# Last attention: one unit in four turned by TensorE, three by VectorE and DMA, with the value products split in two

**Profiler page.** One profiled execution on the slowest core, in us unless ns is written; L12 is line 12 of the kernel. 1 busy time (PEld: TensorE's weight loads), 2 busy tenths in 40 slices (PEclk: granted clock), 3 DMA queues, 4 the chain that ended last, 5 costly groups with the idle time before them and its releaser, 6 DMA issues. The chain is left out here.

```text
span 3139.0 us, 34101 instructions
## 1 busy us (share of the span) xinstructions
PE 2490.7 (79%) x11904; PEld 1299.3 (41%) x11904; DVE 1881.6 (60%) x4079; ACT 1112.5 (35%) x2015; POOL 790.0 (25%) x494
## 2 busy tenths in 40 slices
PE   6889953856878698688799778789878888987885
PEld 2333321324455345344444434354534444454443
DVE  5677741146866671677584377768247766626665
ACT  1434411212423351444352144435134444414442
POOL 1004444420000240233241033324013323302331
PEclk8999966875969799999999889999989889999997
DMA  7411054853100201255500245530025551013553
GB/s 233 114 28 29 14 149 143 284 196 114 61 7 14 88 1 68 67 134 132 129 35 7 82 108 134 129 114 7 30 80 135 133 121 69 8 68 81 134 133 90
DMA packets 113976, 290.52 MB, mean 93 GB/s; under 512 B 37222, under 2 KB 57318, under 8 KB 107786
## 3 DMA queue, kind: packets, MB, share of 16 engines
q1 hardware_dynamic: 93210, 243.85, 26.8%
q10 hardware_dynamic: 13424, 35.94, 5.1%
q0 software_dynamic: 7168, 8.50, 0.9%
HBM read 119.81 MB, written 29.74 MB: 48 GB/s over the span
## 5 line engine op out<-in xcount | busy, mean ns | idle before, releaser
L820 POOL TENSOR_SCALAR pbuf<-pbuf,recip 128x1024 f32<-128x1024 f32 x128 | 364.7, 2849 | 1122.4 <-DVE recip L740 1122.4
L681 PE MATMUL ps<-kH,qT 64*128 64x512 f32 x1024 | 308.4, 729 | 168.4 <-ACT pbuf L780 165.6
L780 ACT ACTIVATE pbuf<-ps,least 128x1024 f32<-128x1024 f32 x256 | 283.6, 1111 | 436.4 <-DVE least L733 261.9
L733 DVE CUSTOM_DVE_ANT_0 ps<-ps,mask 128x1024 f32<-128x1024 f32 x256 | 307.2, 1242 | 114.0 <-PE ps L681 113.3
L587 POOL TENSOR_SCALAR pbuf<-pbuf,recip 128x512 f32<-128x512 f32 x128 | 200.4, 1577 | 448.6 <-DVE recip L508 448.6
L746 DVE STREAM_TRANSPOSE pbuf<-pbuf 128x2048 f32<-128x2048 f32 x128 | 295.5, 2309 | 0.4
L695 PE MATMUL ps<-work,vh 128*64 128x256 f32 x2048 | 235.2, 382 | 2.3 <-ACT wide L792 2.3
L558 ACT ACTIVATE pbuf<-ps,least 128x512 f32<-128x512 f32 x256 | 172.7, 686 | 158.0 <-DVE least L498 157.8
L681 PEld LDWEIGHTS ps<-kH,qT 64*128 64x128 f32 x1024 | 103.4, 218 | 299.6 <-ACT pbuf L780 213.5
L1465 ACT ACTIVATE early<-ps 128x1536 f32<-128x1536 f32 x86 | 123.9, 1441 | 199.9 <-PE ps L1298 199.9
L695 PEld LDWEIGHTS ps<-work,vh 128*64 128x64 f32 x2048 | 143.2, 137 | 110.2 <-issue 47.2
(11 more groups left out here) (343 smaller groups left out, 3983.4 us busy)
## 6 DMA issues: line engine op xcount, KB each, us to landing
work<-pbuf SPq DMA_DIRECT2D x768, 128.0 KB, 3.8
work<-pbuf ACTq DMA_DIRECT2D x256, 128.0 KB, 4.1
early<-in_L_wgu SPq DMA_DIRECT2D x24, 768.0 KB, 6.6
expert_rows<-zero_rows SPq DMA_DIRECT2D x16, 1024.0 KB, 11.4
yg<-expert_rows SPq DMA_DIRECT2D x16, 1024.0 KB, 6.1
early<-in_L_wd SPq DMA_DIRECT2D x24, 384.0 KB, 7.6
arena<-in_L_wo SPq DMA_DIRECT2D x8, 1024.0 KB, 10.4
arena<-in_L_wff SPq DMA_DIRECT2D x4, 2048.0 KB, 9.4
```

The source lines that it names most:

```text
L681: last = nc.tensor.matmul(scores(n)[:, kb * BANK:(kb + 1) * BANK], q_of(g, s, qt), k_of(g, s, kb), start=True, stop=True)
L733: nc.vector.tensor_tensor_reduce(out=x, in0=x, in1=mask, scale=1.0, scalar=FMAX, op0=add, op1=ALU.min, accum_out=least[:, n % 8:n % 8 + 1])\
L780: nc.scalar.activation(unit(n), scores(n).rearrange("p (j r) -> p j r", j=strips), ACT.Exp, bias=least[:, n % 8:n % 8 + 1], scale=-1.0, ac ...
L820: nc.gpsimd.tensor_scalar(unit(n), unit(n), recip[:, n % 8:n % 8 + 1], None, mult).then_inc(pool_divided, 1)
```

**Timings so far.**

- median of 3 runs: 3138.93 us (3137.17 to 3166.91)
- the profiled execution: 3140.79 us, its span 3139.0 us
- PE busy: 2490.7 us, 79%
- DVE busy: 1881.6 us, 60%
- ACT busy: 1112.5 us, 35%
- POOL busy: 790.0 us, 25%
- L746, transposes of the blocks: 128 of 2309 ns
- L768, DMAs that move the blocks: 768 from SyncE's queue, 256 from ScalarE's, 128 KB each

**Task.**

```python
xn = layer_norm(x, g1, b1)
ln_lat = layer_norm(latents, g2, b2)
q = ln_lat @ Wq
kv = jnp.concatenate([xn, ln_lat], axis=1) @ Wkv
k, v = jnp.split(kv, 2, axis=-1)
q, k, v = (to_heads(q), to_heads(k), to_heads(v))
weight = jnp.einsum('bhld,bhnd->bhln', q * scale, k * scale)
weight = jnp.where(full_mask[:, None, None, :], weight, neg)
weight = jax.nn.softmax(weight.astype(jnp.float32), axis=-1).astype(q.dtype)
out = jnp.einsum('bhln,bhnd->bhld', weight, v)
out = out.transpose(0, 2, 1, 3).reshape(b, l, heads * dim_head)
return out @ Wout
```

**Patch.** Of the four units of a half, three still go through VectorE's transposes and the DMAs; the fourth is turned by eight TensorE transposes of 128x128. They write into the ring of three score places as an entry of its own, and ScalarE copies the result to the turned buffer. A score therefore waits for entries of the ring (`taken`), which are exponentials and these copies. VectorE transposes two units for the first pair of a half and one for the second, and each DMA carries 96 KB in place of 128 KB; their number is the same. The value products of a half are issued in two parts of 16 matmuls, in two successive pairs, and the projections of the next group get other slots; the values of a group are now made in the group itself. The diff is cut to its core: semaphores, the count of the jobs and signatures are left out.

```diff
@@ -621,12 +623,21 @@
 
+    def entry(n):
+        return n + max(0, n // 4 - 1)
+
+    def entry_turned(h):
+        return min(4 * (h + 2), groups * per) + h
+
+    def place(e):
+        b = e % 3 * 2
+        return ps[:, b:b + 2, :].rearrange("p b k -> p (b k)")
+
     def scores(n):
-        b = n % 3 * 2
-        return ps[:, b:b + 2, :].rearrange("p b k -> p (b k)")
+        return place(entry(n))
 
     def unit(n):
-        return probs[n // 4 % 2][:, :, n // 2 % 2, n % 2, :]
+        return lasts[n // 4 % 2] if n % 4 == 3 else probs[n // 4 % 2][:, :, n % 4, :]
 
...
@@ -674,7 +683,7 @@
             if p:
-                pe.wait_ge(exp_ready, 2 * p - 1)
+                pe.wait_ge(taken, entry(2 * p) - 1)
             for kb in range(2):
...
@@ -683,19 +692,31 @@
 
-        def values(h):
+        def turn_last(h):
+            e = entry_turned(h)
+            pe.wait_ge(taken, e - 2)
+            pe.wait_ge(act_divided, 2 * h + 2)
+            x = unit(4 * h + 3)
+            for c in range(2 * NT):
+                last = nc.tensor.transpose(place(e)[:, c * P:(c + 1) * P], x[:, c * P:(c + 1) * P], ident)
+            last.then_inc(turned_tile, 1)
+
+        def values(h, part, of):
             g, half = divmod(h, 2)
-            pe.wait_ge(moved[h % 2], arrivals * (h // 2 + 1))
-            if half == 0:
-                all_kept(need_values[g])
-            if h:
-                pe.wait_ge(av_kept, h)
-            for c in range(2 * NT):
+            if part == 0:
+                pe.wait_ge(moved[h % 2], arrivals * (h // 2 + 1))
+                pe.wait_ge(taken, entry_turned(h) + 1)
+                if half == 0:
+                    all_kept(need_values[g])
+                if h:
+                    pe.wait_ge(av_kept, h)
+            for c in range(part * 2 * NT // of, (part + 1) * 2 * NT // of):
                 for s in range(2):
                     last = nc.tensor.matmul(ps[64 * s:64 * (s + 1), 6, half * 256:(half + 1) * 256], v_of(g, s, c),
-                                            pts[half][:, :, :, s, c, :].rearrange("p a t q -> p t a q"),
+                                            pts[half][:, :, s::2, c, :].rearrange("p a t q -> p t a q"),
                                             start=c == 0, stop=c == 2 * NT - 1)
-            last.then_inc(av_ready, 1)
+            if part == of - 1:
+                last.then_inc(av_ready, 1)
 
...
@@ -703,14 +724,19 @@
                 project(job)
-            if p >= 4 and p % 2 == 0:
-                values(p // 2 - 2)
+            if p >= 5 and p % 2:
+                values(p // 2 - 2, 1, 2)
+            if p >= 2 and p % 2 == 0:
+                turn_last(p // 2 - 1)
             for job in before[2 * p + 1]:
                 project(job)
+            if p >= 4 and p % 2 == 0:
+                values(p // 2 - 2, 0, 2)
+        turn_last(N // 2 - 1)
 
         def rest():
-            values(N // 2 - 2)
-            values(N // 2 - 1)
+            values(N // 2 - 2, 0, 1)
+            values(N // 2 - 1, 0, 1)
 
...
@@ -735,14 +761,15 @@
         def invert(n):
-            v.wait_ge(exp_ready, n + 1)
+            v.wait_ge(taken, entry(n) + 1)
             at = slice(n % 8, n % 8 + 1)
             v.wait_ge(pool_divided, p + 1)
-            v.wait_ge(act_divided, p + 1)
-            x = probs[p // 2 % 2][:, :, p % 2, :, :].rearrange("p j s r -> p j (s r)")
+            if p % 2 == 0:
+                v.wait_ge(act_divided, p + 1)
+            x = probs[p // 2 % 2][:, :, 0:2, :].rearrange("p j u r -> p j (u r)") if p % 2 == 0 else unit(2 * p)
             nc.vector.transpose(x, x).then_inc(turned, 1)
...
@@ -765,8 +792,8 @@
         for a, j in stay if diagonal else cross:
-            eng.dma_start(pts[h % 2][32 * j:32 * (j + 1), a, :, :, :, :].rearrange("p t s c q -> p (t s c q)"),
-                          probs[h % 2][32 * a:32 * (a + 1), j, :, :, :].rearrange("p t s r -> p (t s r)"))                    .then_inc(moved[h % 2], 16)
+            eng.dma_start(pts[h % 2][32 * j:32 * (j + 1), a, 0:3, :, :].rearrange("p u c q -> p (u c q)"),
+                          probs[h % 2][32 * a:32 * (a + 1), j, :, :].rearrange("p u r -> p (u r)"))                    .then_inc(moved[h % 2], 16)
 
...
@@ -777,9 +804,21 @@
                 act.wait_ge(moved[p // 2 % 2], arrivals * (p // 4))
-            nc.scalar.activation(unit(n), scores(n).rearrange("p (j r) -> p j r", j=strips), ACT.Exp,
+            to, x = unit(n), scores(n).rearrange("p (j r) -> p j r", j=strips)
+            if n % 4 == 3:
+                to = to.rearrange("p (c j k) -> p j c k", c=2 * NT, j=strips)
+                x = scores(n).rearrange("p (j c k) -> p j c k", c=2 * NT, j=strips)
+            nc.scalar.activation(to, x, ACT.Exp,
                                  bias=least[:, n % 8:n % 8 + 1], scale=-1.0,
-                                 accum_out=sums[:, n % 8:n % 8 + 1]).then_inc(exp_ready, 1)
+                                 accum_out=sums[:, n % 8:n % 8 + 1]).then_inc(taken, 1)
+
+        def keep_turned(h):
+            act.wait_ge(turned_tile, h + 1)
+            if h >= 2:
+                act.wait_ge(av_ready, h - 1)
+            nc.scalar.activation(pts[h % 2][:, :, 3, :, :].rearrange("p a c q -> p c a q"),
+                                 place(entry_turned(h)).rearrange("p (c a q) -> p c a q", c=2 * NT, a=strips),
+                                 ACT.Copy).then_inc(taken, 1)
 
...
@@ -798,8 +837,10 @@
                 exponent(2 * p + 3)
-            if p >= 5 and p % 2:
-                keep_values((p - 5) // 2)
+            if p >= 2 and p % 2 == 0:
+                keep_turned(p // 2 - 1)
+            if p >= 6 and p % 2 == 0:
+                keep_values(p // 2 - 3)
             for n in (2 * p, 2 * p + 1):
...
@@ -810,6 +851,8 @@
                 move(act, p // 2, True)
+        keep_turned(N // 2 - 1)
+        keep_values(N // 2 - 3)
         keep_values(N // 2 - 2)
...
@@ -2830,15 +2873,17 @@
         def jobs3(g):
-            def keys(kb):
+            def keys(g, kb):
                 return (lambda pe: key_product(g, kb, 7),
 
-            def vals(kb):
+            def vals(g, kb):
                 return (lambda pe: value_product(g, kb, 7),
 
-            return [q_job(wqx, latT, g), keys(0), keys(1), vals(0), vals(1)]
+            mine = [(1, "", vals(g, 0)), (6, "values", vals(g, 1))] if g else []
+            following = [(0, "", q_job(wqx, latT, g + 1)), (2, "", keys(g + 1, 0)), (4, "scores", keys(g + 1, 1))] if g + 1 < HP else []
+            return following + mine
 
...
@@ -2852,14 +2897,16 @@
 
-        att3 = attention_moved(nc, sem, "a3", ps, HP,
+        att3 = attention_moved(nc, sem, "a3", ps, ident, HP,
                          lambda g, s, qt: qT[g % 2][head(s), qt * P:(qt + 1) * P],
                          lambda g, s, c: vh[g % 2][:, c, s * DH2:(s + 1) * DH2], mask3[:, :],
-                         [pbuf[:, 4 * i:4 * i + 4, :].rearrange("p j (t s r) -> p j t s r", t=2, s=2) for i in range(2)],
+                         [pbuf[:, 4 * i:4 * i + 3, :].rearrange("p x (y r) -> p (x y) r", r=256)
+                          .rearrange("p (j u) r -> p j u r", j=4) for i in range(2)],
+                         [pbuf[:, 4 * i + 3, :] for i in range(2)],
                          [work[:, i * 4096:(i + 1) * 4096].rearrange("p (x c q) -> p x c q", c=8, q=32)
-                          .rearrange("p (a t s) c q -> p a t s c q", a=4, t=2) for i in range(2)],
-                         sums, recip, least, wide, jobs3, (0, 2, 4, 5, 6), 3)
+                          .rearrange("p (a u) c q -> p a u c q", a=4) for i in range(2)],
+                         sums, recip, least, wide, jobs3)
 
...
@@ -2875,7 +2922,7 @@
             last_values = att3[0](pe, background)
-            pe.wait_ge(att3[6], HP * 2 * NT)
+            pe.wait_ge(att3[6], HP * 2 * NT + HP * NT // 2)
             pe.wait_ge(att3[5], 2 * (HP - 1))
```

More of the change, by code:

```diff
@@ L589, in attention_pairs, with attention_moved @@
     return tensor, vector, scalar, av_kept, jobs_kept, plan, divider
-def attention_moved(nc, sem, name, ps, groups, q_of, k_of, v_of, mask, probs, pts, sums, recip, least, out,
-                    jobs, slots, score_jobs):
+def attention_moved(nc, sem, name, ps, ident, groups, q_of, k_of, v_of, mask, probs, lasts, pts, sums, recip, least, out,
+                    jobs):
     per = 2 * NT
@@ L608, in attention_moved @@
     least_ready = sem(name + "_least_ready")
-    exp_ready = sem(name + "_exp_ready")
+    taken = sem(name + "_taken")
     recip_ready = sem(name + "_recip_ready")
+    turned_tile = sem(name + "_turned_tile")
     pool_divided = sem(name + "_pool_divided")
@@ L638, in plan @@
             g, i = divmod(n, per)
[L639 to L648, removed]
+            own = [(kind, job) for slot, kind, job in jobs(g) if slot == i]
+            before[n] = [job for _, job in own] + background.get(n, [])
+            for _, job in own:
```

(7 more changed lines are left out.)

**After the run.** Run time went up by 1.3%.

The changed kernel takes 3183.89 us (median of 10 runs, 3177.19 to 3197.85) against 3141.49 us for the kernel before (10 runs), a ratio of 1.0134 with a 95% interval of 1.011 to 1.0158: slower by 42 us, where 3070 was forecast.

What follows compares the result with a forecast made beforehand. A loop of waits, 15.6 us per half, was taken to bound the last attention; shortened to 13.4, it left TensorE at 13.7, the half at 14.5: 1.1 us less over about 62 halves, 69 us, giving 3070 us, range 3035 to 3125.

Steps and rivals of the forecast that it cites:

- What bounds the kernel before: Last attention: a loop of waits once per half, not an engine, sets the pace, 15.6 us from start to start.
- The loop shortened to 13.4 us: Wait loop per half after the change: exponentials 2.4, VectorE transpose 1.2, twelve DMA issues 7.6, landing 2.2 us.
- TensorE at 13.7 us per half: TensorE as next limit: 12.7 us of work per half plus about 1.0 for eight added transposes, before waits.
- I put the half at 14.5 us: Half with waits in TensorE's order added: 1.1 us less over about 62 halves, 69 us in all.
- The way to the other side: Transposes 1.0, copy 1.1, exponential wait 1.1 in line with scores: half gains 3.2, saves 2.2; near 3200 us; slower 0.11.

**Why the prediction was wrong.**

**The main cause.** Two things happened, and neither was in the forecast. First, the halves did not become shorter. The change took away the wait that set the pace, that of the exponentials for the moved probabilities, and the order of ScalarE's program became the limit: a half in the middle of an attention took 16.5 us, where it had taken 16.2. The copy that empties the one bank of the value products stands in the pair after the one in which they end, behind two exponentials and the copy of the turned tile, and TensorE waits 3 us for it in every second half. And four DMA issues, 2.7 us, stand ahead of exponentials whose scores are ready 0.8 us before the issues end. Emptying the bank one pair earlier took the kernel from 3184 to 3117 us, putting the issues behind those exponentials did the same alone, and both together gave 3061 us and halves of 14.5 us. Either gain of 67 us lies between the first and the last exponential of the attentions (68 and 66 us in the traces).

Second, the 42 us that the kernel lost came nearly all at the ends of the four attentions, by the profiled execution of each kernel. From the last exponential to the end of the last value product it took 37.5 us in three of them and 34.5 in the last, where it had taken 27.7, 27.7, 28.1 and 24.9: 39 us more together, against 5 us between the first and the last exponential of the four. By the chain of waits the value product of an earlier half, the last projection of the values, ScalarE's four issues and the last turned copy now follow the last exponentials there one after the other: a product of 56 matmuls that began 3.0 us after them in the last sequence now begins 14.4 us after them. With both edits of ScalarE's order the ends took 33.6 and, in the last sequence, 26.3 us; what the rest of their length is due to, the split of the value products or the new slots of the projections, was not isolated.

**What bounds the kernel before: right, but its length was one half's.** The forecast read a loop of exponentials, VectorE's transpose, twelve DMA issues and a landing, 15.6 us per half. After the change the wait of 31.6 us in 200 us for the DMAs was gone. The 15.6 us are one half of the last sequence; the mean in the middle of that sequence is 15.9 us and over the four 16.2.

**The loop shortened to 13.4 us: right, but not reached.** With the bank emptied earlier the loop is on the chain again in every second half, 13.1 us from start to start: the twelve issues take 7.1 us and the landing 2.15, for which the forecast had 7.6 and 2.2. In the changed kernel as it stands it hides behind ScalarE.

**TensorE at 13.7 us per half: about right.** The transposes of a half took 1.04 us, for which 1.0 was forecast. With both edits TensorE is 96% busy in the middle of the last sequence, and a half takes 13.8 us there.

**The step that failed: "I put the half at 14.5 us".** It gave the waits in TensorE's order 0.8 us on top of 13.7, and looked for them only in the ring of score places. Measured were 16.5 us, 2.8 over 13.7. The ring hardly counts: the scores' weight loads waited 2.3 us for exponentials in 200 us. What was overlooked is that the first part of a value product waits until the bank has been emptied of the half before; the change shows both lines, the product in two parts and the copy moved from the odd to the even pair. The four issues of ScalarE's queue were left out; putting them later in the kernel before made it no faster (3152 us, ratio 1.0032). And the sum counted nothing but halves: the ends of the four attentions, 39 us, stood at nothing in it.

**The way to the other side: near in time, wrong in mechanism.** It had 3200 us, by transposes, turned copy and a second exponential in line with the scores of every half. Copy and exponentials are in line, but through the bank of the value products. The transposes are not: with seven of eight left out the kernel took 3210 us, 26 more. And most of the loss does not lie in the halves at all, so that its time came near is luck.

**The clock's part.** The run with seven of eight transposes left out shows it: TensorE has less to do, waits 0.8 us longer ahead of the value product, and then runs it more often at the lower clock (3.3 us in the mean, where the changed kernel has 2.8 and 1.95 is usual). The clock over the whole kernel is no lower after the change than before (0.889 to 0.899 against 0.881 to 0.894), so it does not explain the 42 us by itself; its share on the chain was not separated.

**Still open.** The earlier eviction was expected to bring 90 us or more and brought 67. By its chain the half it shortens meets the DMA loop, and the other half keeps ScalarE's issues and the wait for the query bank; in three sequences that other half even grew, mostly from 16.0 to 17.6 us. Why later issues gain 1.1 us per half where 0.8 were read from the trace is open too. With both edits the three earlier sequences, which carry work for the next sequence beside the attention, have halves of 14.6 to 14.7 us where the last has 14.0; why was not tried.

**What to carry to other kernels.**

When a change takes away the wait that sets the pace, read the programs of the engines that used to sit in that wait, in order: what cost nothing there (DMA issues, evictions) can now count. A bank with one buffer is best emptied right where its product ends; when a product is split, its eviction moves with the second part, and the next first part comes closer. Read the end of a loop too: work that the change puts behind the last step of the loop is paid once for every time the loop is run, here 9 to 10 us four times, and no sum over the steps in the middle shows it. The Trainium skill, page "Perfetto Trace Analysis", section "Optimization Strategy", says of the same gap repeating that it can mean there isn't enough SBUF or PSUM for the next tile; here the gap of 3 us in every second half was the wait for a single PSUM bank, and an earlier copy closed it without a second one.

**What the runs showed of the hardware.**

Taking away 0.8 us of transposes per half made the kernel 26 us slower: behind the longer idle time TensorE ran more often at its lower clock (in the half shown 7 us of matmuls, granted 0.50 and 0.60; over 26 such waits 3.3 us in the mean for 16 matmuls in place of 2.8). And a DMA issue costs the issuing engine about 0.6 us of its own stream whether it carries 128 KB or 96 KB (0.59 us for SyncE's undisturbed ones in both kernels): four of them took ScalarE 2.7 us.
